# Earlier loads, an earlier root and a subtraction for a cast in the two close stages of a decoder layer

## Chip, cores and metric

One core of a Trainium2 chip runs the kernel. The metric is the device time of one execution in microseconds (us), as the median of several runs. Lower is better.

## What is computed

The reference is one post-norm decoder layer on `x` of shape 4 x 1024 x 256 with 16 heads of 16 channels, in float32:

```python
x = _layernorm(x + _L0_attn_ref(x, ...), axis=-1)             # causal linear attention, 128 random features
x = _layernorm(x + _L0_xattn_ref(x, ctx_1024, ...), axis=-1)  # causal softmax attention, 154 memory rows in front
x = _layernorm(x + _L0_ffn_ref(x, ...), axis=-1)              # 16 routed experts (4 per token) and 2 shared ones
```

The linear attention ends in `y = num / den` and `y @ W_proj + b_proj`. The softmax attention ends in the same projection of its own `y`. The mixture of experts first needs the router scores `sigmoid(x @ router_weight.T)`. So between two heavy stages there is always the same closing work: divide by the denominator, project, add the residual, normalise, and prepare what the next stage reads.

## The kernel before

The kernel runs six stages one after the other, each in a `Phase` of its own with its own semaphores: `project` (q, k and v of the first attention), `linear_attention`, `close_attention` with `stage=1`, `softmax_attention`, `close_attention` with `stage=2`, and `experts`. All engines meet at the end of a stage. Intermediate tensors go through DRAM.

The change touches `close_attention`, which is written once for both close stages. In the code `on` is true for stage 1. The 4096 tokens are eight tiles of 512 tokens. A tile is named by the row `b` (0 to 3) and `half` (0 or 1), and tile n is `2 * b + half`. The input buffers `y`, `inv` and `x`, and their products `yn` and `xb`, exist twice, one for each half. Per tile the engines do this:

- A load is five DMAs (`CloseInputs.load`, L247 to L257): two of `y` (L252) and two of `inv`, the reciprocal denominators repeated over 16 channels (L255), of 256 KB each, and one of `x` with 512 KB (L256). In `y` and `inv` the outermost dimension of each DMA is 8 heads. `load_inputs(eng, b, half)` (L829) waits until `biased` says that POOL is through with tile (b, half), and then loads tile (b + 1, half) into the same buffers.
- POOL (`inputs`, L895) waits for the load, writes `yn = y * inv` (L899) and `xb = x + bias` (L900). `root` (L902) computes `rstd = var ^ -0.5` on 128 x 4 values. In stage 2 POOL also computes the low parts of six of the experts' weights (`weights.remainder`, L1584), one after each `inputs`.
- PE (`row`, L975) transposes the normalised tile (L982), projects a later tile out of `yn` (`out_project`, L935: one tile ahead in stage 1, two in stage 2), and then computes q, k and v from the transposed tile in stage 1 (L946, L953), or the router's product in stage 2 (L963, L972).
- DVE adds the projection and `xb` into `z` (L1077), takes the statistics (L749 to L754, the last writes `var`), waits for POOL's root and writes the normalised tile `xn` (L1087). `z` has one buffer, so the next tile's sum waits for this tile's `xn`.
- In stage 1 each of q and k is stored as three bfloat16 parts that sum up to the float32 value. ACT writes the first part (L1043) and the float32 value `full` (L1047) for four blocks s of 128 channels: s = 0 and 1 are q, s = 2 and 3 are k. DVE's `split` then computes for a pair of blocks `rest = full - first` (L1096), the second part as a cast of `rest` (L1099), and the third as `rest - second` (L1102). The order on DVE is: sum and statistics of the next tile, `split` of q, `xn` of the next tile, `split` of k, and the copy of v (L1109).
- SP issues the stores in program order. In stage 2 its order per tile n is: load of tile n + 2, store of `xn` (L850), store of the transposed tile (L855). Each store waits for its producer, and a load behind it on SP's queue waits with it.

An instruction that reads what DVE has just written is kept apart from it by `chain.link`, a wait of DVE for its own semaphore.

Of the kernel before, what the change touches and what calls it, by code (L numbers as in the profile page):

```python
# [30 lines left out]
ALU = mybir.AluOpType  # L31
# [3 lines left out]
B, T, C = 4, 1024, 256  # L35
# [721 lines left out]
def close_attention(nc, io, stage, closing, weights=None, softmax=None):  # L757
# [9 lines left out]
    on = stage == 1  # L767
# [3 lines left out]
    with Phase(nc, f"cl{stage}") as ph:  # L771
# [19 lines left out]
        if on:  # L791
            w_qkv, bias_qk, bias_v = closing.w_qkv, closing.bias_qk, closing.bias_v
            full = ph.sb("full", [P, NS, TILE])
# [42 lines left out]
        def _(sp):  # L836
# [7 lines left out]

            def batch_row(b, more):
                for half in range(HALVES):
                    if not on and more:
                        load_inputs(sp, b, half)
                    sp.wait_ge(normed[half], b + 1 + START)
                    sp.dma_start(xo_d[bass.ds(b * T + half * TILE, TILE)].rearrange("(n p) c -> p n c", p=P),  # L850
                                 xn[:, half]).then_inc(stored[half], 16)
                    cols = slice(half * TILE, (half + 1) * TILE)
                    if not on:
                        sp.wait_ge(t_done, tile(b, half) + 1 + START)
                        sp.dma_start(io["xT3"][bass.ds(b * C, C), cols].rearrange("(a p) t -> p a t", p=P),  # L855
                                     xT[:, half]).then_inc(stored_T[half], 16)
                        continue
                    for s in range(NS):

                        sp.wait_ge(qk_split[s % 2], use(b, half, s) + 1 + START)  # L860
                        sp.dma_start(out[s // CT][:, bass.ds(b * C + (s % CT) * P, P), cols].rearrange("r c t -> c r t"), parts[:, s]).then_inc(qk_out[s], 16)
                    sp.wait_ge(v_full, tile(b, half) + 1 + START)
                    rows = io["v"][bass.ds(b * T + half * TILE, TILE)].rearrange("(n p) w -> p n w", p=P)
                    sp.dma_start(rows, v[:, half].rearrange("p n h d -> p n (h d)")).then_inc(v_out[half], 16)

            for b in range(B):
                if on and b == B - 2:
                    for s in range(NS):
                        sp.wait_ge(qk_out[s], 16 * HALVES + START)
                    for half in range(HALVES):  # L870
                        sp.wait_ge(v_out[half], 16 + START)
                    softmax.load_queries(sp, io)
                if on and b == B - 1:
                    softmax.load_keys(sp, io)
                batch_row(b, b + 1 < B)
# [13 lines left out]
        def _(pool):  # L889
# [23 lines left out]
            for b in range(B - 1):  # L913
                root(b, AHEAD % 2)
                inputs(b + 1, 0)
                if not on:
                    weights.remainder(pool, 2 * b)
                root(*((b + 1, 0) if on else (b, 1)))
                inputs(b + 1, 1)
                if not on:  # L920
                    weights.remainder(pool, 2 * b + 1)
# [136 lines left out]
        def _(dve):  # L1058
# [32 lines left out]
            def split(b, half, pair):  # L1091

                for s in pair:
                    dve.wait_ge(qk_full[s % 2], use(b, half, s) + 1 + START)
                    dve.wait_ge(qk_first, tile(b, half) * NS + s + 1 + START)
                    ins = nc.vector.tensor_tensor(rest[:, s], full[:, s], parts[:, s, 0], ALU.subtract)  # L1096
                chain.link(ins)
                for s in pair:
                    ins = nc.vector.tensor_copy(parts[:, s, 1], rest[:, s])  # L1099
                chain.link(ins)  # L1100
                for s in pair:
                    nc.vector.tensor_tensor(parts[:, s, 2], rest[:, s], parts[:, s, 1],  # L1102
                                            ALU.subtract).then_inc(qk_split[s % 2], 1)
# [920 lines left out]
```

## Time and profile before

| | us |
|---|---|
| median of 3 runs | 2100.08 |
| lowest and highest run | 2094.69, 2101.81 |
| profiled execution, its own time | 2103.71 |
| span of its profile | 2101.6 |
| mean granted TensorE clock | 0.946 |

The profile is one execution. Its span is the time from the first to the last instruction, and 2.1 us of the execution's time lie outside it. Times inside are in us from the start of the span. "Idle before" is the time for which an engine stood still ahead of an instruction, with what ended it. The DMA share is the mean busy share of the core's 16 DMA engines. Where a timeline row says x2 or x4 it merges as many instructions, from the start of the first to the end of the last.

### The profile page before, as it was taken

How to read it: one execution, taken by the hardware profiler on the slowest of the kernel's cores; microseconds unless marked ns; L12 is line 12 of the kernel's file. 1: busy time of each engine (PE TensorE's matmuls, PEld its weight loads, DVE VectorE, ACT ScalarE, POOL GpSimd, SP SyncE). 2: the span in 40 equal slices, each digit the busy share in tenths (PEclk: the TensorE clock that was granted, in tenths of full speed). 3: DMA queues.
4: the chain of work that ended last, by engine and by line, in shares of the span. 5: the costliest groups of instructions: out<-in, count | busy, mean ns of one | idle time of the engine just before them, and what ended most of it. 6: DMA issues, size and time to landing. Idle time of an engine off the chain costs nothing. (4 is left out here: it accounts for less than half of the span.)

```text
span 2101.6 us, 38064 instructions
## 1 busy us (share of the span) xinstructions
PE 1883.8 (90%) x13184; PEld 1195.6 (57%) x13184; DVE 1487.0 (71%) x3864; ACT 912.6 (43%) x1398; POOL 432.6 (21%) x616
## 2 busy tenths in 40 slices
PE   7968899997887899899999999776899999999997
PEld 4646676775554233333333333244688788888886
DVE  7954455554797878788778888142988877777776
ACT  5534454553323156556556666512333223332322
POOL 2143343311332411111111111353500000000000
PEclk9989999998999599999999999978999999999999
DMA  5798576661587643434335330576100000000000
GB/s 172 221 184 139 97 122 107 103 164 43 180 233 205 88 66 59 79 58 69 72 58 76 55 68 27 152 212 201 56 31 1 31 31 1 31 31 1 21 11 11
DMA packets 146279, 187.31 MB, mean 89 GB/s; under 512 B 48002, under 2 KB 112098, under 8 KB 141502
## 3 DMA queue, kind: packets, MB, share of 16 engines
q1 hardware_dynamic: 120606, 139.93, 27.4%
q0 software_dynamic: 9552, 30.43, 9.5%
q10 hardware_dynamic: 15952, 14.63, 2.8%
q8 instruction: 114, 1.87, 0.4%
q14 instruction: 55, 0.45, 0.1%
HBM read 114.33 MB, written 70.20 MB: 88 GB/s over the span
## 5 line engine op out<-in xcount | busy, mean ns | idle before, releaser
L1453 ACT ACTIVATE sa_prob<-sa_ps_s 128x1024 f32<-128x1024 f32 (+3 forms) x480 | 376.3, 825 | 282.7 <-PE sa_ps_s L1362 203.0
L1511 DVE CUSTOM_DVE_ANT_0 sa_ps_m<-sa_ps_m,sf_later 128x282 f32<-128x282 f32 (+4 forms) x640 | 278.5, 461 | 55.3 <-PE sa_ps_m L1335 54.1
L1514 DVE TENSOR_REDUCE sa_piece_max<-sa_ps_m 128x1 f32<-128x512 f32 x384 | 259.2, 688 | 45.5 <-PE sa_ps_m L1335 44.9
L1852 DVE SCALAR_TENSOR_TENSOR mo_acc<-mo_ps_o,mo_keep,mo_acc 128x256 f32<-128x256 f32 x512 | 212.2, 476 | 71.7 <-PE mo_ps_o L274 71.6
L1335 PE MATMUL sa_ps_m<-sa_k,sa_q 96*128 96x512 bf16 (+4 forms) x768 | 211.7, 336 | 21.0 <-DVE sa_max_parts L1542 7.4
L1718 ACT ACTIVATE mo_h_hi<-mo_h 128x512 fp32r<-128x512 f32 x144 | 91.0, 632 | 273.3 <-DVE mo_h L1834 273.3
L1489 POOL TENSOR_SCALAR_AFFINE_SELECT sa_prob<-sa_prob 128x256 f32<-128x256 f32 x256 | 102.7, 408 | 502.7 <-ACT sa_prob L1453 500.2
L1335 PEld LDWEIGHTS sa_ps_m<-sa_k,sa_q 96*128 96x128 bf16 x768 | 66.6, 99 | 242.1 <-issue 111.5
L734 DVE TENSOR_TENSOR la_att<-la_ps_att,lf_cap 128x512 f32<-128x512 f32 x128 | 88.4, 691 | 111.4 <-PE la_ps_att L642 111.4
L272 PE MATMUL mo_ps_o<-mh_lo,mo_h_hi 128*128 128x256 f32 x576 | 162.6, 282 | 0.9 <-DVE mo_h_lo L1838 0.9
L274 PE MATMUL mo_ps_o<-mh_hi,mo_h_hi 128*128 128x256 f32 x576 | 163.1, 283 | 0.0
L273 PE MATMUL mo_ps_o<-mh_hi,mo_h_lo 128*128 128x256 f32 x576 | 163.1, 283 | 0.0
L1362 PE MATMUL sa_ps_s<-sa_q,sa_k 99*128 99x512 bf16 (+3 forms) x672 | 160.8, 333 | 2.1 <-ACT sa_prob L1453 2.0
L642 PE MATMUL la_ps_att<-la_phi_qT,la_phi_kT 128*128 128x128 f32 x1024 | 147.7, 288 | 15.7 <-issue 15.0
L687 ACT ACTIVATE la_phi_kT<-la_ps_kT 128x512 f32<-128x512 f32 x128 | 76.4, 597 | 195.5 <-PE la_ps_kT L623 195.5
L1834 DVE TENSOR_TENSOR mo_h<-mo_silu,mo_ps_u 128x512 f32<-128x512 f32 x144 | 98.9, 687 | 83.3 <-PE mo_ps_u L274 80.5
L1714 ACT ACTIVATE mo_silu<-mo_ps_g 128x512 f32<-128x512 f32 x144 | 85.9, 596 | 159.9 <-PE mo_ps_g L274 159.9
L642 PEld LDWEIGHTS la_ps_att<-la_phi_qT,la_phi_kT 128*128 128x128 f32 x1024 | 128.5, 197 | 26.4 <-issue 23.0
L272 PE MATMUL mo_ps_g<-mo_x_lo,mh_hi 128*128 128x512 f32 x288 | 116.7, 405 | 25.7 <-DVE mo_h L1834 15.1
L1379 PE MATMUL sa_ps_y<-sa_prob,sa_v 128*17 128x512 f32 (+3 forms) x1152 | 120.0, 491 | 0.3 <-POOL sa_prob L1489 0.2
L273 PE MATMUL mo_ps_g<-mo_x_hi,mh_lo 128*128 128x512 f32 x288 | 115.7, 402 | 0.0
L272 PEld LDWEIGHTS mo_ps_o<-mh_lo,mo_h_hi 128*128 128x128 f32 x576 | 110.2, 191 | 6.6 <-DVE mo_h_lo L1838 1.4
(221 smaller groups left out, 3832.5 us busy)
## 6 DMA issues: line engine op xcount, KB each, us to landing
la_q<-s_q_parts POOLq DMA_DIRECT2D x72, 128.0 KB, 5.9
la_k<-s_k_parts POOLq DMA_DIRECT2D x72, 128.0 KB, 7.8
sa_q<-s_q_parts SPq DMA_DIRECT2D x72, 128.0 KB, 5.2
sa_k<-s_k_parts SPq DMA_DIRECT2D x66, 128.0 KB, 7.2
s_y<-la_y SPq DMA_DIRECT2D x16, 512.0 KB, 3.6
s_x<-cl_xn SPq DMA_DIRECT2D x16, 512.0 KB, 5.2
s_y<-sa_y SPq DMA_DIRECT2D x16, 512.0 KB, 3.2
mw_raw<-experts SPq DMA_DIRECT2D x18, 384.0 KB, 4.2
```

The source lines that it names most:

```text
L272: nc.tensor.matmul(out, left[0], right[1], start=start, stop=False)
L273: nc.tensor.matmul(out, left[1], right[0], start=False, stop=False)
L274: return nc.tensor.matmul(out, left[0], right[0], start=False, stop=stop)
L642: last = nc.tensor.matmul(ps_att[:, j], phi_kT[:, d, j], phi_qT[:, d, j], start=True, stop=True)
L1335: nc.tensor.matmul(ps_m[:, s, 0:hi - lo], qs, k[g][0:STACK, j, PAD + lo:PAD + hi], start=True, stop=True, skip_group_check=True).then_inc( ...
L1362: last = nc.tensor.matmul(ps_s[:, s, jj, 0:TILE - first], keys, q[g][:, j, queries], start=True, stop=True)
L1379: last = nc.tensor.matmul(ps_y[32 * j:32 * j + V1, first:TILE], values, prob[:, prob_slot(g, units[j // 2]), j % 2, 0:TILE - first], start ...
L1453: nc.scalar.activation(dst, src, ACT.Exp, scale=HD ** -0.5).then_inc(expd[s], 1)
L1489: nc.gpsimd.affine_select(out=square, in_=square, compare_op=ALU.is_ge, fill=0.0, base=0, pattern=[[0, 2], [1, P]], channel_multiplier=-1) ...
L1511: nc.vector.tensor_tensor_reduce(ps_m[:, s, 0:hi - lo], ps_m[:, s, 0:hi - lo], later[:, BANK + lo - first:BANK + hi - first], 1.0, -BIG, A ...
L1514: nc.vector.tensor_reduce(piece_max[:, j, t, n:n + 1], ps_m[:, s, 0:hi - lo], AX.X, ALU.max).then_inc(piece_done[s], 1)
L1852: last = nc.vector.scalar_tensor_tensor(acc[:, t], ps_o[:, s, t], keep[:, n * TB + t, i - 1:i], acc[:, t], ALU.mult, ALU.add)
```

## The change

It has three parts. First, in stage 2 SP's order per tile n becomes: load of tile n + 3, store of `xn` of tile n, store of its transposed tile. The load of tile 2 is issued ahead of all of that. Each load still waits for `biased` of the tile whose buffers it fills. Second, in stage 2 POOL's root of an odd tile comes ahead of a weight remainder in place of behind it; the root of an even tile stays behind one. In stage 1 that order is unchanged. Third, in stage 1 the second part of q is no longer cast from `rest`: it is written as `full - first` a second time, by a subtraction with bfloat16 output that stands right behind the one that writes `rest`. The second part of k is still a cast.

```diff
@@ close_attention, SP @@
             def batch_row(b, more):
                 for half in range(HALVES):
-                    if not on and more:
-                        load_inputs(sp, b, half)
+                    if not on and half == 0 and more:
+                        load_inputs(sp, b, 1)
+                    if not on and half == 1 and b + 2 < B:
+                        load_inputs(sp, b + 1, 0)
                     sp.wait_ge(normed[half], b + 1 + START)
...
+            if not on:
+                load_inputs(sp, 0, 0)
             for b in range(B):
@@ close_attention, POOL @@
             for b in range(B - 1):
                 root(b, AHEAD % 2)
                 inputs(b + 1, 0)
+                root(*((b + 1, 0) if on else (b, 1)))
                 if not on:
                     weights.remainder(pool, 2 * b)
-                root(*((b + 1, 0) if on else (b, 1)))
                 inputs(b + 1, 1)
                 if not on:
                     weights.remainder(pool, 2 * b + 1)
@@ close_attention, DVE, split @@
                     ins = nc.vector.tensor_tensor(rest[:, s], full[:, s], parts[:, s, 0], ALU.subtract)
+                    if pair[0] == 0:
+                        ins = nc.vector.tensor_tensor(parts[:, s, 1], full[:, s], parts[:, s, 0], ALU.subtract)
                 chain.link(ins)
-                for s in pair:
-                    ins = nc.vector.tensor_copy(parts[:, s, 1], rest[:, s])
-                chain.link(ins)
+                if pair[0]:
+                    for s in pair:
+                        ins = nc.vector.tensor_copy(parts[:, s, 1], rest[:, s])
+                    chain.link(ins)
                 for s in pair:
                     nc.vector.tensor_tensor(parts[:, s, 2], rest[:, s], parts[:, s, 1],
```

## Rows read from the trace of the kernel before

**Rows 1.** The page's busy us; first step of its chain (start, us, what).

```profile
PE 1883.8 (90%) x13184; PEld 1195.6 (57%) x13184; DVE 1487.0 (71%) x3864; ACT 912.6 (43%) x1398; POOL 432.6 (21%) x616
...
1453.52 3.89 DMA mo_xT<-s_xT
```

**Rows 2.** Waits, 1355 to 1453: us in total, times, longest us.

```profile
DVE cl_xn L1087 <- POOL cl_rstd L906: 43.4, 8, 9.3
POOL cl_yn L899 <- DMA c_x<-s_x: 28.6, 6, 6.7
```

**Rows 3.** Timeline of POOL, second close: start us, us, instruction [idle before <- cause].

```profile
1367.73 2.34 POOL L899 TENSOR_TENSOR cl_yn<-c_y,c_inv 128x1024 f32<-128x1024 f32 x1 [3.35 <-DMA c_x<-s_x]
...
1380.51 2.34 POOL L899 TENSOR_TENSOR cl_yn<-c_y,c_inv 128x1024 f32<-128x1024 f32 x1 [5.38 <-DMA c_x<-s_x]
...
1386.86 1.03 POOL L906 TENSOR_TENSOR cl_rstd<-cl_var,cl_power 128x4 f32<-128x4 f32 x1
...
1429.87 2.35 POOL L899 TENSOR_TENSOR cl_yn<-c_y,c_inv 128x1024 f32<-128x1024 f32 x1 [2.98 <-DMA c_x<-s_x]
...
1436.25 1.02 POOL L906 TENSOR_TENSOR cl_rstd<-cl_var,cl_power 128x4 f32<-128x4 f32 x1
```

**Rows 4.** Timeline of SP's DMA issues, second close stage.

```profile
1356.60 1.27 SPq L252 DMA_DIRECT2D c_y<-s_y  x2
...
1365.83 0.37 SPq L850 DMA_DIRECT2D s_x<-cl_xn  x1
...
1368.60 1.34 SPq L252 DMA_DIRECT2D c_y<-s_y  x2
...
1447.10 0.36 SPq L855 DMA_DIRECT2D s_xT<-cl_xT  x1
```

**Rows 5.** Windows: stretch, length, PE, PEld, DVE, ACT, POOL, clock, DMA share, GB/s.

```profile
1424.50:1428.40 3.90, 3.90 (x13) 2.47 (x13) 1.38 (x4) 0.00 (x0) 2.38 (x2) 0.81 0.54 178
1448.00:1449.50 1.50, 1.03 (x3) 0.11 (x1) 0.00 (x0) 0.43 (x1) 0.00 (x0) 1.00 0.97 343
1393.20:1394.20 1.00, 0.00 (x0) 0.00 (x0) 0.00 (x0) 0.27 (x2) 0.69 (x1) 1.00 0.08 28
1405.20:1407.80 2.60, 0.77 (x8) 0.53 (x5) 2.52 (x6) 1.14 (x2) 2.38 (x2) 1.00 0.20 64
```

**Rows 6.** Timeline of DVE, then POOL, one tile of the first close.

```profile
575.29 0.69 DVE L1096 TENSOR_TENSOR cl_rest<-cl_full,cl_parts 128x512 f32<-128x512 f32 x1
576.64 0.69 DVE L1096 TENSOR_TENSOR cl_rest<-cl_full,cl_parts 128x512 f32<-128x512 f32 x1 [0.66 <-ACT cl_full L1047]
577.37 4.95 DVE L1099 CAST cl_parts<-cl_rest 128x512 bf16<-128x512 f32 x2
583.57 1.38 DVE L1087 TENSOR_SCALAR cl_xn<-cl_z,cl_moments,cl_rstd 128x256 f32<-128x256 f32 x4
586.18 0.76 DVE L1099 CAST cl_parts<-cl_rest 128x512 bf16<-128x512 f32 x2
...
575.44 1.42 POOL L906 TENSOR_TENSOR cl_rstd<-cl_var,cl_power 128x4 f32<-128x4 f32 x1 [11.24 <-DVE cl_var L754]
576.83 2.71 POOL L899 TENSOR_TENSOR cl_yn<-c_y,c_inv 128x1024 f32<-128x1024 f32 x1
579.50 2.53 POOL L900 TENSOR_TENSOR cl_xb<-c_x,c_bias 128x1024 f32<-128x1024 f32 x1
```

**Rows 7.** Timeline of PE, first close: transposes and out projections.

```profile
585.00 1.09 PE L982 MATMUL cl_ps_t<-c_ident,cl_xn 128*128 128x128 f32 x8 [2.89 <-DVE cl_xn L1087]
585.92 5.31 PE L935 MATMUL cl_ps_o<-c_w,cl_yn 128*128 128x256 f32 x16
...
605.44 3.62 PE L935 MATMUL cl_ps_o<-c_w,cl_yn 128*128 128x256 f32 x16
```

**Rows 8.** Timeline of DVE, then POOL, in the projection stage.

```profile
52.05 2.83 DVE L495 TENSOR_TENSOR pj_rest<-pj_full,pj_parts 128x512 f32<-128x512 f32 x1
...
51.81 2.52 POOL L459 TENSOR_TENSOR pj_x_lo<-pj_x,pj_x_hi 128x1024 fp32r<-128x1024 f32 x1 [10.02 <-ACT pj_x_hi L418]
```

## The prediction

> **What bounds the kernel now.** I read the page first, then the chain, then the two close stages. TensorE is busy for 90% of the span, and the chain in order of time starts only at 1453.52, where the experts load their first tile [rows 1]. The stages are joined end to end, so what a close stage saves moves everything behind it, and each close stage has to be read by itself.
>
> In the second close stage two waits stand out: DVE's normalisation waits 43.4 us for POOL's root, and POOL's product waits 28.6 us for landings, six times [rows 2]. They are one wait. POOL computes the root of tile n behind the inputs of tile n + 1, so the root of tile 2 comes at 1386.86, after the landing of tile 3 at 1380.51 [rows 3]. The reader should ask next what delays a landing: a late issue or a slow transfer. The load of tile 2 is issued from 1356.60 and lands at 1367.73; the load of tile 3 is issued only at 1368.60, behind the stores of tile 0, and takes 11.9 us more [rows 3, 4]. A late issue, then. But the windows show the DMA engines at a share of 0.54 and 178 GB/s over 3.9 us in which little but one load is in flight, against 0.97 and 343 GB/s under a store alone, the one issued at 1447.10 [rows 4, 5]. A load's `y` and `inv` seem to run on half of the engines, and that half is the queue that matters. Between 1358 and the landing of tile 7 it is idle for little: 0.08 of share in 1.0 us and 0.20 in 2.6 us are the two clear gaps [rows 5]. So the stage is near the throughput of that half, and not only late in issuing.
>
> The Trainium skill agrees ("DMA: Bandwidth & Descriptors", the section on why a DMA increments its semaphore by 16): a copy uses the largest number of engines up to 16 that divides its slowest dimensions, which is 8 for 8 heads.
>
> In the first close stage DVE works almost without a pause. What the reader should see is a pair of casts of 4.95 us, while POOL computes `yn` and `xb`; the casts end at 582.32, right behind `xb` at 582.03, and `xn` starts at 583.57 [rows 6]. PE has then stood idle for 2.89 us in front of the transposes of that `xn` [rows 7]. Six of the eight tiles have this overlap, so whatever moves `xn` there moves the stage.
>
> **Part one, earlier loads.** Nothing is added; per tile five DMAs, of which the first two take SP 1.27 us [rows 4], move ahead of two stores. Loads keep their wait for `biased`. Data of the first load flow from about 1358.0, and tile 7 lands at 1429.87 [rows 3]: 71.9 us for six loads and ten stores. A store costs 1.5 us (0.52 MB at 343 GB/s [rows 5]), so ten cost 15.0. The gaps cost 2.4 us, counted against a share of 0.5: 1.0 x (1 - 0.08/0.5) + 2.6 x (1 - 0.20/0.5). A load therefore costs (71.9 - 15.0 - 2.4) / 6 = 9.1 us of the busy half, and a tile 12.1, against POOL's own 7.4 (product, sum and remainder from 1380.51 to 1386.86, and a root of 1.03). After the change the next load is always queued before the last one ends, since it is issued 4.7 us after a landing and the other one takes 9.1. The gaps go. Also only the stores of tiles 0 to 3 stand ahead of the load of tile 7, eight and not ten. The gain at the landing of tile 7 is 2.4 + 2 x 1.5 = 5.4 us. From there to the root of tile 6 it is 6.4 us [rows 3], with the same instructions as now, and the end of the stage follows. What is late next is again the same half of the DMA engines.
>
> The stores that are passed land later, by up to two loads (18.2 us). Who waits for that is the normalisation of tile n + 2, which needs the same `xn` buffer, and ACT's copy of the transposed tile. The store of tile 0 is issued at 1365.83 and the root of tile 2 follows at 1386.86 [rows 3, 4], 21 us on, and in the new order a root stays behind the inputs of a tile whose load stands in front of that store. So I put this at 0; without that cover it costs what the store is late.
>
> The bounds of a load: 9.1 us from the sum, and 7.4 us if a full queue lets it run all the way at the 178 GB/s of its best stretch (1.05 MB of `y` and `inv` in 5.9 us, half of `x` in 1.5). I take 9.1, as it comes from six loads.
>
> **Part two, the root ahead of a remainder.** It takes some 1.7 us (6.35 less two operations of 2.34) from in front of every odd root [rows 3]. With landings 12 us apart and POOL needing 7.4, POOL has 4.6 us to spare, so this is hidden: 0. The remainders are needed only in the next stage. At the tail the order is as before.
>
> **Part three, a subtraction for a cast.** Per tile two casts and one link go, two subtractions come. A subtraction takes 0.69 us, and a cast that POOL doesn't disturb 0.38 (0.76 for two) [rows 6], so 16 of them add 5.0 us of work. It would pay if it escaped POOL. It doesn't: the projection stage has the same instruction, a subtraction of two SBUF tensors of 128 x 512, beside a POOL product, and it took 2.83 us and ended at 54.88, behind POOL's 54.33 [rows 8]. So I replay the tile of rows 6 with alternating turns. Before: rest 1, `yn`, cast, `xb`, cast, third parts. After: the second part of block 0 fits into the 0.66 us in which DVE waits for ACT [rows 6]; then rest 1, `yn`, second part of block 1, `xb`, third parts. `xb` starts some 0.27 us later and one cast (0.38) no longer follows it: `xn` comes 0.1 us earlier. Five tiles have this; a sixth, where the load lands late, loses 0.2; the other two gain 0.2 or nothing. That is -0.5 us in sum. The other bound: POOL's root, which runs from 575.44 to 576.86, stands where the new subtraction wants to start (575.98). If it keeps DVE out, the subtraction ends near 577.4, `yn` goes ahead of rest 1, and the turns end at 584.4: 0.8 us later, or +4.0 in five tiles. No row shows a subtraction against a root's first half. Rest 1 starts at 576.64 beside its last 0.2 us and still takes 0.69 [rows 6], so a root doesn't hold to its end. I take +1.0, nearer to the lower bound.
>
> The Trainium skill has a stricter rule ("SBUF — State Buffer", the section on two separate sides): a GpSimd operation and a DVE operation with two SBUF inputs exclude each other for the whole instruction. By it the sum of this part would be +4.0 and not +1.0; the row on rest 1 speaks against it for the root.
>
> **The sum.** -5.4 + 0 + 1.0 = -4.4 us. Against the profiled execution, 2103.7 becomes 2099.3. The median of the runs was 3.6 us lower, so I forecast 2100.1 - 4.4 = 2095.7.
>
> **The rivals.**
> - A full queue makes loads cheaper, 7.4 us each. Tile 7 lands at 1358 + 6 x 7.4 + 8 x 1.5 = 1414.4, which is 15.5 us earlier: 2085.6. For it: the low GB/s occurs in the first part of each load. Against it: those stretches come in the middle of a busy queue too.
> - The early loads gain nothing, because two loads on the same half of the engines slow each other by as much as the gaps held: +1.0, 2101.1.
> - The subtraction is not held up where the cast was. `xn` could then come 4 us earlier, and PE's idle 2.89 us [rows 7] limits the gain to 6 x 2.9 = 17.4: 2100.1 - 17.4 - 5.4 = 2077.3. Rows 8 speak against it.
> - Slower than before: the root does hold DVE out. It decides from the point where it keeps the access beyond 576.2, which lets `yn` in ahead of rest 1. Then six tiles lose 0.8 each (4.8), and PE waits longer in each. The out projection took 5.31 us in one tile and 3.62 in the next [rows 7], since the lower clock was granted in part of the first; three more tiles of the slow kind cost 3 x 1.7 = 5.1. Together 9.9 - 5.4 = +4.5: 2104.6. Rest 1 speaks against it. Without any gain of the loads it would pass 2106.
>
> By the rule on whole instructions quoted above this rival would be the likely case.
>
> **Chances.** Forecast 0.55, cheaper loads 0.17, no gain of the loads 0.14, root in the way 0.08, subtraction free 0.06. A measurement here tells about 0.3% (6.3 us) from no change. The forecast's own range is 2091 to 2100, so 0.17 of its 0.55 lies beyond -6.3; with the two faster rivals, faster has 0.40. Slower by over 6.3 us needs the root in the way and no gain of the loads: 0.03. The rest is 0.57. The range 2084 to 2103 leaves out the free subtraction, half of the root's case and a little of the ends.
>
> **What would show it.** Loads: the first issue of tile 3's load near 1361.2 and not 1368.6; stretches at a share near 0.5 stay as frequent; landings 12 us apart, tile 7 near 1424.5. Landings 10 us apart would show cheaper loads. POOL's waits for landings stay, now followed by a root without a remainder in half of them. Subtraction: the two second parts of q span the yn-to-xb turns, one of them at 2 us or more; a mean near 0.69 would prove me wrong. The distance from `xn` to `xn` in the first close stage stays within 1 us of what it is. A PE that waits for POOL's root in the second close stage through late stores would also break the forecast.

## The result, and the profile after the change

| | before | after |
|---|---|---|
| median of 20 runs each, us | 2095.0 | 2089.43 |
| lowest to highest, us | 2088.24 to 2101.81 | 2078.79 to 2097.12 |
| profiled execution: time (span), us | 2103.7 (2101.6) | 2092.77 (2090.7) |

The ratio is 0.9968 with a 95% interval of [0.9957, 0.9978]: 5.6 us less, about the 0.3% that a measurement of this kernel can tell from no change.

The two profiled executions differ by 10.9 us, twice what the medians do, so I cut each span at marks that every trace has: the first product of POOL in each close stage, the start of the last subtraction that writes `rest` in the first close stage, and SP's first load of the experts. Here are the lengths between the marks for all kernels of this document, in us. The experiments' names are explained below.

| profile | up to 1st close | 1st close | between | 2nd close | rest |
|---|---|---|---|---|---|
| before | 513.1 | 155.1 | 683.6 | 101.7 | 648.1 |
| e2, subtraction alone | 507.6 | 154.4 | 680.4 | 104.3 | 647.8 |
| e5, roots alone | 504.0 | 154.0 | 684.0 | 103.8 | 646.9 |
| e9, wait alone | 510.4 | 152.1 | 680.8 | 100.9 | 648.2 |
| after | 509.2 | 153.6 | 680.8 | 98.9 | 648.2 |
| e1, loads alone | 509.2 | 153.8 | 679.8 | 98.9 | 648.8 |
| e11, spread alone | 511.5 | 153.7 | 678.5 | 110.6 | 648.7 |
| e4, wide rows | 511.6 | 152.7 | 680.7 | 111.1 | 649.3 |
| e10, loads and wait | 514.0 | 154.6 | 681.2 | 90.1 | 649.2 |
| e3, change and wait | 509.6 | 154.3 | 678.6 | 91.9 | 646.8 |
| e6, e3 and spread | 505.5 | 150.4 | 682.1 | 84.4 | 646.3 |
| e7, e3 and new 1st close | 512.0 | 130.6 | 682.6 | 91.3 | 647.5 |
| e8, e6 and e7 together | 508.1 | 130.5 | 683.3 | 85.9 | 649.0 |

No kernel touches the first column, and yet it runs from 504.0 to 514.0. So 3.9 of the 10.9 us come from ahead of everything that was changed, and 2.8 more from between the close stages. What the change made is in the columns of the close stages: the second went from 101.7 to 98.9, or from 102.7 if one takes the mean of the four profiles without earlier loads or spread reads. That is 2.8 to 3.8 us of the 5.6 in the medians. Where the rest lies, single profiles can't tell. The first stayed within the 152.1 to 155.1 that kernels with the old casts show.

The page of after, engines' busy us, against [rows 1]:

```profile
PE 1873.8 (90%) x13184; PEld 1192.7 (57%) x13184; DVE 1517.0 (73%) x3864; ACT 912.3 (44%) x1398; POOL 434.4 (21%) x616
```

DVE is busy for 30.0 us more than before, with the same 3864 instructions. The prediction accounts for 5.0 us of it, the longer instructions of part three. The first close stage has 3.5 us of it (122.8 to 126.3), and the second, where DVE's instructions are unchanged, 27.6 (41.0 to 68.6).

The waits of after, for the second close stage, 1343 to 1440, against [rows 2]:

```profile
POOL cl_rstd L910 <- DVE cl_var L754: 28.2, 7, 5.7
...
PE cl_ps_t L986 <- DVE cl_xn L1091: 22.1, 7, 6.1
...
DVE cl_xn L1091 <- POOL cl_rstd L910: 12.5, 8, 3.4
...
POOL cl_yn L903 <- DMA c_x<-s_x: 4.4, 1, 4.4
```

POOL's waits for landings fell from 28.6 us to 4.4, and DVE's for the root from 43.4 to 12.5. In their place POOL's root waits 28.2 us for DVE's variance, and PE waits for the normalisation. Now POOL's timeline in this stage (start, us, instruction, idle before it), against [rows 3], and after it DVE's normalisations:

```profile
1365.28 1.02 POOL L910 TENSOR_TENSOR cl_rstd<-cl_var,cl_power 128x4 f32<-128x4 f32 x1
1366.28 1.80 POOL L1591 TENSOR_TENSOR mh_lo<-mw_raw,mh_hi 128x768 fp32r<-128x768 f32 x1
1368.04 2.39 POOL L903 TENSOR_TENSOR cl_yn<-c_y,c_inv 128x1024 f32<-128x1024 f32 x1
1370.40 2.38 POOL L904 TENSOR_TENSOR cl_xb<-c_x,c_bias 128x1024 f32<-128x1024 f32 x1
1372.74 1.84 POOL L1591 TENSOR_TENSOR mh_lo<-mw_raw,mh_hi 128x768 fp32r<-128x768 f32 x1
1378.39 1.02 POOL L910 TENSOR_TENSOR cl_rstd<-cl_var,cl_power 128x4 f32<-128x4 f32 x1 [3.81 <-DVE cl_var L754]
1379.38 2.35 POOL L903 TENSOR_TENSOR cl_yn<-c_y,c_inv 128x1024 f32<-128x1024 f32 x1
...
1414.34 2.39 POOL L903 TENSOR_TENSOR cl_yn<-c_y,c_inv 128x1024 f32<-128x1024 f32 x1
...
1424.69 1.02 POOL L910 TENSOR_TENSOR cl_rstd<-cl_var,cl_power 128x4 f32<-128x4 f32 x1 [3.81 <-DVE cl_var L754]
```

```profile
1356.31 1.38 DVE L1091 TENSOR_SCALAR cl_xn<-cl_z,cl_moments,cl_rstd 128x256 f32<-128x256 f32 x4 [1.26 <-POOL cl_rstd L910]
...
1366.44 8.30 DVE L1091 TENSOR_SCALAR cl_xn<-cl_z,cl_moments,cl_rstd 128x256 f32<-128x256 f32 x4 [3.39 <-POOL cl_rstd L910]
...
1379.55 5.33 DVE L1091 TENSOR_SCALAR cl_xn<-cl_z,cl_moments,cl_rstd 128x256 f32<-128x256 f32 x4 [1.33 <-POOL cl_rstd L910]
```

These two views are the case. The last two rows of POOL are the product of tile 7 and the root of tile 6. A landed load lets POOL go on right behind its root, and the normalisation that the root released stands beside POOL's remainder, product and sum. It takes 8.30 us beside a remainder, the product, the sum and a second remainder, 5.33 beside a product and a sum alone, and 1.38 where POOL is idle. Its four instructions get one turn for each of POOL's: 1366.44 + 8.30 is 1374.74, right behind POOL's second remainder, which ends at 1374.58. One line of the view by tiles says the same for all 32 instructions of the stage (min/median/max ns), first of before, then of after:

```profile
L1087 DVE TENSOR_SCALAR cl_xn<-cl_z,cl_moments,cl_rstd x32: 404/407/414, 1364.4 to 1444.5; 128x256 f32<-128x256 f32 x32
```

```profile
L1091 DVE TENSOR_SCALAR cl_xn<-cl_z,cl_moments,cl_rstd x32: 398/1102/2433, 1356.3 to 1433.5; 128x256 f32<-128x256 f32 x32
```

Five of the eight normalisations are lengthened, by 28.7 us in all, which is nearly the whole 30.0 on the page. Before, POOL was still waiting for a landing when the normalisations of tiles 0 to 5 ran, and for the last two it had no product left to compute.

The Trainium skill has the rule for the port that DVE and GpSimd (POOL) share ("SBUF — State Buffer", the section on two separate sides): where DVE's operation has two SBUF inputs or runs in a 2-port mode, whichever of the two engines starts first has the port for its whole instruction. I applied that only to subtractions and casts. This row shows a `tensor_scalar` on f32 from SBUF to SBUF held out as well: 0.40 us alone, up to 2.43 us beside POOL.

Last the SP issues of the stage, against [rows 4], and one tile of the first close stage, DVE and then POOL, against [rows 6]:

```profile
1352.94 1.27 SPq L252 DMA_DIRECT2D c_y<-s_y  x2
...
1365.35 1.27 SPq L252 DMA_DIRECT2D c_y<-s_y  x2
```

```profile
570.49 0.69 DVE L1100 TENSOR_TENSOR cl_rest<-cl_full,cl_parts 128x512 f32<-128x512 f32 x1
571.10 0.68 DVE L1102 TENSOR_TENSOR cl_parts<-cl_full,cl_parts 128x512 bf16<-128x512 f32 x1
571.95 0.69 DVE L1100 TENSOR_TENSOR cl_rest<-cl_full,cl_parts 128x512 f32<-128x512 f32 x1 [0.17 <-ACT cl_full L1051]
572.56 2.84 DVE L1102 TENSOR_TENSOR cl_parts<-cl_full,cl_parts 128x512 bf16<-128x512 f32 x1
575.44 3.33 DVE L1109 TENSOR_TENSOR cl_parts<-cl_rest,cl_parts 128x512 bf16<-128x512 f32 x2
578.69 1.37 DVE L1091 TENSOR_SCALAR cl_xn<-cl_z,cl_moments,cl_rstd 128x256 f32<-128x256 f32 x4
```

```profile
570.63 1.42 POOL L910 TENSOR_TENSOR cl_rstd<-cl_var,cl_power 128x4 f32<-128x4 f32 x1 [10.77 <-DVE cl_var L754]
572.03 2.83 POOL L903 TENSOR_TENSOR cl_yn<-c_y,c_inv 128x1024 f32<-128x1024 f32 x1
574.81 2.80 POOL L904 TENSOR_TENSOR cl_xb<-c_x,c_bias 128x1024 f32<-128x1024 f32 x1
```

The load of tile 3 is issued at 1352.94, 9.3 us behind the stage's first product (at 1343.64); the same distance from the first product of before, at 1351.85, gives 1361.15, where 1361.2 was forecast. In the first close stage the second part of block 0 takes 0.68 us beside the root, that of block 1 2.84 us beside POOL's product. Four other tiles with this overlap show the same two values within 0.01 us. From the first subtraction to `xn` it is 8.20 us; in [rows 6] it was 8.28. From the first `xn` of the stage to the last it is 126.8 us, where it was 127.4.

### The profile page after: what moved, and what is told of

It is laid out like the page before. It is cut to its first block and busy times, and to the rows that moved or that the text cites. A ratio compares the mean times of both kernels' runs of the same rounds, so it can differ in the third digit from the quotient of the medians.

```text
span 2090.7 us, 38064 instructions
## 1 busy us (share of the span) xinstructions
PE 1873.8 (90%) x13184; PEld 1192.7 (57%) x13184; DVE 1517.0 (73%) x3864; ACT 912.3 (44%) x1398; POOL 434.4 (21%) x616
## 5 line engine op out<-in xcount | busy, mean ns | idle before, releaser
L1841 DVE TENSOR_TENSOR mo_h<-mo_silu,mo_ps_u 128x512 f32<-128x512 f32 x144 | 98.9, 687 | 83.5 <-PE mo_ps_u L274 80.7
L1721 ACT ACTIVATE mo_silu<-mo_ps_g 128x512 f32<-128x512 f32 x144 | 85.9, 596 | 159.9 <-PE mo_ps_g L274 159.9
L272 PE MATMUL mo_ps_g<-mo_x_lo,mh_hi 128*128 128x512 f32 x288 | 115.9, 402 | 28.3 <-DVE mo_h L1841 16.9
## 6 DMA issues: line engine op xcount, KB each, us to landing
s_y<-la_y SPq DMA_DIRECT2D x16, 512.0 KB, 3.6
s_x<-cl_xn SPq DMA_DIRECT2D x16, 512.0 KB, 6.1
s_y<-sa_y SPq DMA_DIRECT2D x16, 512.0 KB, 3.2
```

The source lines that it names most:

```text
L272: nc.tensor.matmul(out, left[0], right[1], start=start, stop=False)
```

## The experiments

Theory A, found in the profile of the change, was that DVE's normalisation is held out wherever a landed load lets POOL work beside it, and that this took back much of what the earlier loads gave. The rivals were that landings still set the pace, and that one of the other two parts had a share. Ratios are to the kernel before on the same chip. A diff of a part alone is against before.

**e1, the earlier loads alone.** Only SP's order changes.

```diff
-                    if not on and more:
-                        load_inputs(sp, b, half)
+                    if not on and half == 0 and more:
+                        load_inputs(sp, b, 1)
+                    if not on and half == 1 and b + 2 < B:
+                        load_inputs(sp, b + 1, 0)
...
+            if not on:
+                load_inputs(sp, 0, 0)
```

> The kernel before with the earlier loads of the second close stage alone; POOL's order and the casts stay. The second close stage is measured from its first product on POOL to the first load of the experts: 101.7 us before, 98.9 us with the whole change. In the profile of the whole change the normalisation (four instructions of 0.41 us, 1.4 us in all) took 5.3 and 8.3 us in turn, while POOL worked on. Theory A, POOL's operations keep the normalisation out, one operation for each of its instructions: here only product and sum follow a root, so all normalisations take about 5.3 us, the stage is as short as with the whole change or some 3 us shorter (96 to 97 us), and the time is 4 to 7 us under the kernel before. Theory B, the DMA engines alone set the pace, as in my sum: the stage shortens by 5.4 us to 96.3 us with normalisations of 1.4 us. Rival, the root ahead of a remainder is what helped: the stage stays above 99 us.

Measured: 2086.45 against 2096.45, ratio 0.995 [0.9932, 0.9968]. That is at least the gain of the change, from which its interval does not set it apart, and the second close stage has the length of after, 98.9. The 10.0 us between the medians are more than the 4 to 7 expected, and more than the 2.8 that this stage shows in the profile; where the rest lies is open. The normalisation is lengthened in the same five tiles. Timeline of DVE in e1:

```profile
1378.85 6.82 DVE L1091 TENSOR_SCALAR cl_xn<-cl_z,cl_moments,cl_rstd 128x256 f32<-128x256 f32 x4 [1.33 <-POOL cl_rstd L910]
1385.71 1.29 DVE L1081 TENSOR_TENSOR cl_z<-cl_ps_o,cl_xb 128x512 f32<-128x512 f32 x2
1387.03 1.41 DVE L749 BATCH_NORM_STATS2 cl_stats<-cl_z 128x6 f32<-128x256 f32 x4
1388.47 0.38 DVE L752 BATCH_NORM_AGGREGATE cl_moments<-cl_stats 128x2 f32<-128x6 f32 x4
1388.88 0.17 DVE L754 TENSOR_SCALAR cl_var<-cl_moments 128x4 f32<-128x4 f32 x1
1390.39 2.34 DVE L1091 TENSOR_SCALAR cl_xn<-cl_z,cl_moments,cl_rstd 128x256 f32<-128x256 f32 x1 [1.33 <-POOL cl_rstd L910]
```

Here each takes 6.8 us and not the 5.3 that a product and a sum cost, because with the old place of the roots one remainder follows in every tile, instead of two in one tile and none in the next. The rows are a closed loop: 6.82 + 1.29 + 1.41 + 0.38 + 0.17 + 1.33 = 11.4 of the 11.54 us from one normalisation to the next. No DMA is in it. In this stage the bound has passed from the landings to DVE and POOL in turn.

**e2, the subtraction alone**, and **e5, the roots alone**.

```diff
+                    if pair[0] == 0:
+                        ins = nc.vector.tensor_tensor(parts[:, s, 1], full[:, s], parts[:, s, 0], ALU.subtract)
...
-                for s in pair:
-                    ins = nc.vector.tensor_copy(parts[:, s, 1], rest[:, s])
-                chain.link(ins)
+                if pair[0]:
+                    for s in pair:
+                        ins = nc.vector.tensor_copy(parts[:, s, 1], rest[:, s])
+                    chain.link(ins)
```

```diff
+                root(*((b + 1, 0) if on else (b, 1)))
                 if not on:
                     weights.remainder(pool, 2 * b)
-                root(*((b + 1, 0) if on else (b, 1)))
```

> The kernel before with the subtraction in place of the cast alone. My replay of the turns with POOL: one of the two new subtractions of a tile takes 2 to 3 us, the third parts 3.3 us in place of 1.3, the normalised tile comes 0.1 us earlier, the first close stage (first product on POOL to the last subtraction of a first part) is 154 to 155 us against 155.1 us, and the time is the same within 2 us. Rival, the subtraction isn't held up by POOL: the stage is up to 17 us shorter. Rival, the root holds the new subtraction: the stage is 4 to 10 us longer.

> The kernel before with the root of odd tiles ahead of a remainder alone. My prediction puts this at 0, because landings leave POOL time to spare. Theory A (POOL's operations keep the normalisation out) gives the same by another way: the remainder now runs beside the odd tile's normalisation, which goes from 1.4 to about 3 us and gives the 1.8 us back. Time within 2 us of the kernel before. Rival, the root was late only by the remainder: up to three times 1.8 us, 5 us less.

Measured: e2 2095.76 against 2096.45, ratio 0.9996 [0.9985, 1.0007]; e5 2096.85 against 2096.02, ratio 1.0 [0.9986, 1.0014]. Neither can be told from nothing, with intervals of some 2 to 3 us to either side. But e5's trace shows something that the ratio hides. Three of its normalisations take twice their time, the three that a remainder now runs beside:

```profile
1363.36 2.76 DVE L1087 TENSOR_SCALAR cl_xn<-cl_z,cl_moments,cl_rstd 128x256 f32<-128x256 f32 x4 [3.39 <-POOL cl_rstd L906]
```

So the collision needs no landed load, only work of POOL right behind a root, and 1.4 of the 1.8 us by which an odd root comes earlier are given back at once. The first close stage takes 153.6, 154.4 and 154.3 us with the subtraction (after, e2, e3) and from 152.1 to 155.1 with the casts. e2 doesn't touch the second close stage and still shows 104.3 there against 101.7, which says how far a single profile's stage can be trusted: to some 3 us.

**e3, the change, and the normalisation alone on the port.** POOL waits behind each root of the second close stage until `xn` is there.

```diff
                 nc.gpsimd.tensor_tensor(rstd[:, :], var[:, :], power[:, :], ALU.pow).then_inc(rooted, 1)
+                if not on:
+                    pool.wait_ge(normed[half], b + 1 + START)
```

> The whole change, and in the second close stage POOL waits after each root until the normalisation of that tile is done before it goes on. Theory A, POOL keeps the normalisation out: all normalisations take 1.4 us, the alternation of 10.05 and 13.1 us between roots goes, the distance comes down to what the DMA engines allow (10.9 us, from the 23.2 us of a pair of tiles less 1.5 us of idle engines), and the stage is 95 to 96 us against 98.9 us; the time is 3 to 4 us under the whole change. Rival, the normalisation is late because of stores or of its own form: it still takes 5 to 8 us, and the added wait makes the stage longer than 99 us. Rival, the landings take over at once: normalisations of 1.4 us, but the stage stays at 98 to 99 us.

Measured: 2081.54 against 2096.45, ratio 0.9927 [0.9907, 0.9946], and a second close stage of 91.9 us. All normalisations take 1.38 us again, the view by tiles in e3:

```profile
L1093 DVE TENSOR_SCALAR cl_xn<-cl_z,cl_moments,cl_rstd x32: 404/408/415, 1356.2 to 1423.8; 128x256 f32<-128x256 f32 x32
```

An added wait makes the kernel faster: POOL gives up some 1.5 us a tile, and DVE gets back 4 to 7. The gain is larger than the 3 to 4 us expected over the change. With landings at the price of the prediction's sum the stage would not have come below 96.3 (101.7 - 5.4).

**e9, the same wait in the kernel before**, without earlier loads, and **e10, wait and earlier loads** (the edits of e3 and e1) without the other two parts. The edit of e9:

```diff
+                if not on:
+                    pool.wait_ge(normed[half], b + 1 + START)
```

> The kernel before, with one edit: in the second close stage POOL waits after each root until the normalisation of that tile is done. No load is issued earlier. Theory A (the normalisation is lengthened only where a landed load lets POOL work beside it): in the kernel before all eight normalisations take 1.38 us, so there is nothing to protect, POOL has 3 to 6 us of idle time behind each root that stands ahead of inputs, and only the root that a remainder follows moves that remainder by 1.5 us: ratio 0.999 to 1.001, second close stage 99 to 105 us. Rival (the wait pays by itself, whatever the loads do): close to the 5 to 8 us that it gave on top of the change, 2088 to 2091. Rival (the wait costs POOL 1.5 us a tile on its path): up to 12 us longer, 2107.

> The kernel before, with the earlier loads and the wait for the normalisation, but with the roots where they were and the casts kept. Against the whole change with that wait (0.9927 of before) it lacks the root ahead of the remainder and the subtraction. Theory A (DMA landings set the stage once the normalisation is free, so the place of a root still costs nothing): the same stage, 90 to 94 us, ratio 0.992 to 0.995. Rival B (with the loads early and the normalisation free, POOL itself is what a tile waits for, so a remainder of 1.8 us ahead of every second root is on the path): 6 roots by 1.8 us at half of the tiles, the stage 5 us longer, 96 to 98 us, ratio 0.995 to 0.997.

Measured: e9 2096.21 against 2097.22, ratio 0.9999 [0.9982, 1.0017]; e10 2083.96, ratio 0.9936 [0.9914, 0.9958]. So the wait is worth nothing without the loads, as there is no collision to prevent. With them it takes 8.8 us off the stage in the profiles of e1 and e10 (98.9 to 90.1), and 7.0 in those of after and e3 (98.9 to 91.9). In the medians the change with the wait (0.9927) stands apart from the change (0.9968); e1 and e10 (0.995 and 0.9936) lie in the same order, but their intervals overlap. e10 has the remainder ahead of the roots and no subtraction, and its stage of 90.1 us is no longer than e3's 91.9. So rival B of e10, with its 96 to 98, fell: the root's place costs nothing measurable even here. POOL's timeline in e10:

```profile
1376.22 2.36 POOL L903 TENSOR_TENSOR cl_yn<-c_y,c_inv 128x1024 f32<-128x1024 f32 x1 [1.60 <-DVE cl_xn L1093]
...
1386.33 2.35 POOL L903 TENSOR_TENSOR cl_yn<-c_y,c_inv 128x1024 f32<-128x1024 f32 x1 [2.69 <-issue]
...
1396.18 2.36 POOL L903 TENSOR_TENSOR cl_yn<-c_y,c_inv 128x1024 f32<-128x1024 f32 x1 [2.46 <-DVE cl_xn L1093]
...
1406.35 2.34 POOL L903 TENSOR_TENSOR cl_yn<-c_y,c_inv 128x1024 f32<-128x1024 f32 x1 [2.75 <-issue]
```

A product comes every 10.0 us. Between them POOL waits about 1.6 us for the normalisation, and up to 2.75 in all where something else came last. I take that to be landings but haven't shown it; for it speak e3, where landings end two such waits (2.03 and 0.67 us), and e6 below, where loads are faster and POOL never waits more than 1.60 us ahead of a product. If so, with two stores at 1.5 us a load costs 10.0 - 3.0 = 7.0 us when its queue is always full. If not, 7.0 is the most that it costs.

**e4, whole rows in the load.** In the second close stage `y` and the divisors are both read from 128 consecutive rows of `y`. It computes with other numbers there, and moves the same bytes.

```diff
+        if self.stage == 2:
+            for to in (self.y, self.inv):
+                for a in range(CT):
+                    rows = io["y"][bass.ds((b * CT + a) * (HEADS // CT) * 32, P), cols]
+                    eng.dma_start(to[:, half, a], rows).then_inc(self.landed[half], 16)
...
```

> The kernel before, but in the second close stage y and the reciprocals are both read from 128 consecutive rows of y of the same size, with 128 rows outermost and not 8 heads; so this stage computes with other numbers. It measures whether the shape of the loads confines them to half of the DMA engines. Theory, it does: the DMA share under a load alone rises from 0.54 to nearly 1, a load lands 7 to 8 us after its issue and not 11 to 12.5 us, and the stage takes 90 to 93 us against 101.7 us, 9 to 12 us less time in all. Rival, the rate comes from the 2 KB rows in DRAM: landings stay above 11 us and the stage at 100 us or more.

Measured: 2103.63, ratio 1.0038 [1.0025, 1.0052]: slower, where 9 to 12 us less were expected. The transfer is faster, as the windows of e4 show (stretch, length, busy us of PE, PEld, DVE, ACT and POOL, clock, DMA share, GB/s):

```profile
1407.00:1411.00 4.00, 3.52 (x8) 2.87 (x9) 0.00 (x0) 0.00 (x0) 4.00 (x3) 0.50 1.03 358
1411.00:1420.00 9.00, 5.09 (x16) 2.81 (x15) 7.44 (x6) 0.59 (x1) 7.87 (x5) 0.88 0.03 11
```

Little but one load is in flight in the first stretch, and it shows a share of 1.03 and 358 GB/s, where [rows 5] have 0.54 and 178. So the reading that a load ran on half of the engines holds. But it was no gain, and the next experiment, with the kernel's own numbers, says why.

**e11, the same in earnest, alone.** The 16 rows that are read of each head go outermost and the 8 heads inside, and the rows of the out projection's weights are permuted to match.

```diff
-            rows = io["y"].rearrange("(h r) t -> h r t", r=32)[heads, 0:HD, cols]
+            rows = io["y"].rearrange("(h r) t -> h r t", r=32)[heads, 0:HD, cols].rearrange("h r t -> r h t")
...
-            eng.dma_start(self.inv[:, half, a], heads.unsqueeze(1).broadcast_to([HEADS // CT, HD, TILE])).then_inc(self.landed[half], 16)
+            eng.dma_start(self.inv[:, half, a], heads.unsqueeze(0).broadcast_to([HD, HEADS // CT, TILE])).then_inc(self.landed[half], 16)
...
-        a[f"wo{n}"] = np.asarray(wo)
+        a[f"wo{n}"] = np.asarray(wo).reshape(CT, HEADS // CT, HD, C).transpose(0, 2, 1, 3).reshape(C, C)
```

> The kernel before, with one edit: y and the divisors of a load are read with the 32 rows outermost and the 8 heads inside, so that one DMA is spread over all of the engines, and the rows of the out projection's weights are permuted to match. Loads are issued where they were. Theory A (the first close stage is held by DVE and not by loads, the second by late issue plus a transfer): a landing comes some 4 us sooner after its issue (11.9 us now between issue and landing), POOL's product then starts beside the normalisation in some tiles and takes back up to 5 us in each; net second close stage 2 to 12 us shorter, 2084 to 2094. Rival B (faster landings alone give what early issue gave and more, and nothing collides, since POOL's waits are 3 to 6 us long): 7 tiles by 4 us, 2070 or below. Rival C (the landings collide with the normalisation everywhere): no gain, ratio 0.999 to 1.001.

(The rows outermost are 16, the first of 32 for each head, and not 32.)

Measured: 2096.89 against 2097.22, ratio 1.0002 [0.998, 1.0024]; its profiled execution was 8 us above that median, so its 110.6 us for the stage is on the long side. Four rows of e11, of DVE, SP, PE and POOL, show the loop that eats the gain:

```profile
1357.33 6.91 DVE L1087 TENSOR_SCALAR cl_xn<-cl_z,cl_moments,cl_rstd 128x256 f32<-128x256 f32 x4 [1.25 <-POOL cl_rstd L906]
```

```profile
1364.27 0.37 SPq L850 DMA_DIRECT2D s_x<-cl_xn  x1
...
1367.92 1.34 SPq L252 DMA_DIRECT2D c_y<-s_y  x2
```

```profile
1364.29 1.97 PE L982 MATMUL cl_ps_t<-c_ident,cl_xn 128*128 128x128 f32 x8 [8.22 <-DVE cl_xn L1087]
```

```profile
1378.18 2.34 POOL L899 TENSOR_TENSOR cl_yn<-c_y,c_inv 128x1024 f32<-128x1024 f32 x1 [9.36 <-DMA c_x<-s_x]
```

Tile 2 lands early, POOL works beside the normalisation of tile 0, this takes 6.91 us, the stores of tile 0 wait for it, and the load of tile 3 is queued behind those stores. So an early landing makes the next one late, and POOL stands still for 9.36 us. With this late issue, faster loads are worth nothing that an interval of some 5 us to either side shows. My expectation of a small gain was not met; no gain at all was the third case there.

**e6, e3 and the spread loads.** The edits of e3 and e11 on top of the change.

> e3_xn_alone with the partitions of y and the reciprocals in the order 16 channels by 8 heads in both close stages (the rows of the output projection's weights are laid out in the same order), so that the outermost dimension of these loads is 16. Theory, the shape confines them to half of the engines: the share under a load goes from 0.54 to about 1, as in e4_wide, and as POOL leaves the normalisation alone the faster landings count: distances between roots of 8 to 9 us, the second close stage at 80 to 84 us against 92 us of e3_xn_alone, 8 to 12 us less time than e3_xn_alone. In e4_wide the same share came with a longer stage, since early landings let POOL's product in beside the normalisation (6.8 us in place of 1.4). Rival, faster landings are worth nothing: the time of e3_xn_alone within 2 us.

Measured: 2076.08 against 2096.02, ratio 0.9907 [0.9886, 0.9928]; the second close stage takes 84.4 us, 7.5 less than in e3. The medians of e3 and e6 lie 5.5 us apart, but they ran on two chips and the intervals of their ratios overlap, so that the medians alone don't set them apart. It is less than I had expected: a product now comes every 9.2 us, and POOL's own product, sum, remainder, root and wait for `xn` fill nearly all of it (2.35 + 2.35 + 1.8 + 1.0 + 1.6 = 9.1).

**e7, the same care in the first close stage.** On top of e3, POOL waits there until the split of a tile is done before it takes the inputs of a later one, and ACT issues loads one tile earlier so that they are there. The edit also writes out ACT's loop over the rows, in both close stages; the second kept its length with it (91.9 to 91.3).

```diff
+            def after_split(n):
+                for side in qk_split:
+                    pool.wait_ge(side, 2 * n + 2 + START)
...
             if on:
                 root(0, 0)
+                pool.wait_ge(normed[0], 1 + START)
+                for n in range(1, B * HALVES):
+                    if n + 1 < B * HALVES:
+                        if n > 1:
+                            after_split(n - 2)
+                        inputs((n + 1) // HALVES, (n + 1) % HALVES)
+                    root(n // HALVES, n % HALVES)
```

> e3_xn_alone, and in the first close stage POOL's product and sum of tile n + 1 move ahead of the root of tile n, behind DVE's split of k of tile n - 2, where DVE works on PSUM and on statistics; ACT issues each load one tile earlier. Theory, what the two casts and then the two subtractions lost is POOL's hold on SBUF and nothing else: the new subtractions and third parts of q take 0.69 us each, the normalised tile comes 3 to 4 us earlier after the first subtraction (4.5 us and not 8.2), and the first close stage takes 136 to 144 us against 154 us, 10 to 18 us less time than e3_xn_alone. If landings are late the gain is halved. Rival, PE is the next limit at once: less than 5 us.

Measured: 2058.04 against 2096.02, ratio 0.9819 [0.9795, 0.9842]. The first close stage goes from 154.3 to 130.6 us, more than I had expected. DVE and then POOL in a tile of it:

```profile
566.91 0.69 DVE L1119 TENSOR_TENSOR cl_parts<-cl_full,cl_parts 128x512 bf16<-128x512 f32 x1
567.66 0.69 DVE L1117 TENSOR_TENSOR cl_rest<-cl_full,cl_parts 128x512 f32<-128x512 f32 x1
568.27 0.68 DVE L1119 TENSOR_TENSOR cl_parts<-cl_full,cl_parts 128x512 bf16<-128x512 f32 x1
568.99 1.29 DVE L1126 TENSOR_TENSOR cl_parts<-cl_rest,cl_parts 128x512 bf16<-128x512 f32 x2
570.20 1.38 DVE L1108 TENSOR_SCALAR cl_xn<-cl_z,cl_moments,cl_rstd 128x256 f32<-128x256 f32 x4
```

```profile
575.03 2.36 POOL L903 TENSOR_TENSOR cl_yn<-c_y,c_inv 128x1024 f32<-128x1024 f32 x1 [7.16 <-DVE cl_parts L1126]
577.35 2.36 POOL L904 TENSOR_TENSOR cl_xb<-c_x,c_bias 128x1024 f32<-128x1024 f32 x1
```

The whole split costs its bare time. POOL stands idle for 7.16 us first and loses nothing by it, since the stage is now bound by PE. The windows of the whole first close stage, e3 and then e7, show it:

```profile
509.61:663.89 154.28, 127.47 (x439) 84.03 (x440) 125.71 (x242) 48.62 (x72) 52.59 (x24) 0.92 0.70 202
512.01:642.58 130.57, 120.70 (x439) 81.35 (x440) 101.21 (x242) 48.63 (x72) 47.78 (x24) 0.95 0.79 238
```

PE stands idle for 26.8 us of e3's stage and for 9.9 of e7's. That is 16.9 of the 23.7 us. The other 6.8 are PE's own busy time, 127.5 down to 120.7 us for the same 439 instructions, with a mean granted clock of 0.95 in place of 0.92. The step from `xn` to `xn` is 14.65 us (570.20 to 584.85), where it was 17.83 in [rows 6] and the tile ahead of it (565.74 to 583.57), one of the shorter steps of that stage. Here the part that brought nothing, the subtraction for a cast, is at its bare price too. What it would be worth in e7 I didn't measure by itself.

**e8, all of it.** e6 and e7 together.

> e7_stage1_xn with the loads of e6_spread_xn. If both theories hold, the gains add up and the faster landings keep POOL's early products early: 2050 to 2062 us. If PE is the limit in the first close stage, 2068 to 2072 us.

Measured: 2056.19, ratio 0.9807 [0.9785, 0.983]. This is the fastest of all: 2% off the kernel before, six times the gain of the change. Over e7 it gains 1.9 us in the medians, within what the intervals leave open. The first close stage stays at 130.5 us, where PE is the bound, and the second is 5.4 us shorter in the profiles.

## Why the prediction was right or wrong

The forecast of 2095.7 was 4.4 us below the three runs shown then. Measured are 2089.43, which is 5.6 us below the twenty runs beside it; the other 5.1 of the distance are the lower median of before. The gain is by the part that it named, and 2.8 to 3.8 us of it are seen in the stage that it named. The size is near, but partly by luck: the working behind it missed in two places that offset each other.

**Part one, where the gain is: right. Its size: two errors that cancel.** e1 alone gains at least as much as the change. The mis-sized term is "A load therefore costs 9.1 us of the busy half". With a queue that is always full it costs 7.0 or less (e10). The cheaper-loads rival with its 7.4 us was nearer to the true price: it gave 15.5 us of gain, and with the wait e10 and e3 measured 13.3 and 14.9 in the medians, 11.6 and 9.8 in the stage. My sum of 71.9 us priced loads that each ran behind a late issue, and only the two clear gaps were taken off. What fills the other 2 us of a load, the start of its transfer or the end of its queue, the traces don't separate.

What took the gain back is the step that failed: "From there to the root of tile 6 it is 6.4 us, with the same instructions as now, and the end of the stage follows." The same instructions ran, but at other times relative to each other, and it took 10.35 us (1414.34 to 1424.69). The product of tile 7 came 7.3 us earlier in the stage, 4.0 were lost again up to that root and 0.6 behind it, which leaves the 2.8 of the table. In before, [rows 3], POOL is idle for 3.35 and 5.38 us ahead of its products, and the normalisation runs in just that gap. I spoke of the 4.6 us that POOL would have to spare, and didn't ask who lived in POOL's idle time. Earlier landings closed it; five normalisations went from 1.4 to 5.3 or 8.3 us. The wait of e3, e9 and e10 shows both halves: worth nothing without early loads, 7.0 and 8.8 us of the stage with them. The closed loop in e1's rows shows why the stage then doesn't care about landings any more.

I had weighed the shared port for the subtractions in the first close stage. It was the second stage, where no operation was added, that it decided.

**Signs.** The issue of tile 3's load came where forecast. "POOL's waits for landings stay" was wrong: 4.4 us instead of 28.6. "Landings 12 us apart" can't be read from POOL any more, since it no longer waits for them; its product of tile 7 came 7.3 us earlier in the stage, with 5.4 forecast. The half of the engines was right (e4). The step from `xn` to `xn` in the first close stage kept its mean of 18.2 us to 0.1.

**Passed stores: 0, right.** No wait of PE or DVE on a late store is among the stage's waits.

**Part two, 0: right as a size.** e5 gives a ratio of 1.0, and e10 against e3 says that it stays 0 when POOL has the least to spare. The reason given, POOL's 4.6 us to spare, was not all of it: e5's normalisations of 2.76 us give most of the earlier root back before any landing matters.

**Part three, +1.0 within -0.5 and +4.0: not contradicted.** e2's interval reaches from -3.1 to +1.5 us, which leaves out +4.0 and can't tell +1.0 from -0.5 or nothing. The working held in its details: one of two second parts at over 2 us (2.84), the other at 0.68, and `xn` 0.1 us earlier in its tile (8.20 for 8.28). The root did not hold DVE out, so the Trainium skill's rule on whole instructions ("SBUF — State Buffer", the section on two separate sides), by which the sum was +4.0, was too strict for it: 0.68 us beside a root from 570.63 to 572.05.

**The rivals.** "The root in the way" and "no gain of the loads" fell by e2 and e1. "Subtraction free" fell as part of this change. But what it is about, a split that POOL doesn't disturb, is worth more than I had given it: e7 makes it so by holding POOL back, and its first close stage is 23.7 us shorter, where I had put 17.4 as the limit from PE's idle 2.89 us a tile. As a limit on PE's idle time the 17.4 held, with 16.9 measured. What I had not counted is that PE's own work gets shorter too, by 6.8 us, as more of it is granted the full clock. e7 also moves the loads of that stage, and I didn't measure the two apart.

## What to carry to other kernels

When a change makes an engine's inputs come earlier, list what the other engines do in the idle time that this closes; if they share a port or a queue with it, the time of their instructions is part of the sum. A row of 1.38 us is a price only together with its neighbours. Where two engines exclude each other and one of them has time to spare, let that one wait on purpose for the short instruction that others need: here an added wait brought 0.4%, where the change that it was added to had brought 0.3%.

## What the runs showed of the hardware

A `tensor_scalar` of 128 x 256 f32 from SBUF to SBUF takes 0.40 us on DVE alone, and up to 2.43 us beside POOL's `tensor_tensor` operations of 1.8 to 2.4 us; each instruction of DVE gets in once for each of POOL's. POOL's `pow` on 128 x 4 doesn't do that to a DVE subtraction beside it: in five tiles the subtraction took 0.68 us within a `pow` of 1.42. POOL itself loses little: its product takes 2.39 us in such a stretch and 2.34 alone.

One load of `y` whose outermost dimension is 8 heads ran at a DMA share of 0.54 and 178 GB/s; 128 whole rows gave 1.03 and 358 GB/s (e4). With 16 rows outermost and the kernel's own numbers nothing was gained where issue was late (e11), and where it was early and POOL waited (e6) the stage was 7.5 us shorter in the profiles.

In the first close stage PE's 439 instructions took 127.5 us at a mean granted clock of 0.92, with 26.8 us of idle time among them (e3), and 120.7 us at 0.95 with 9.9 (e7).
